# Attention on one core: scores and values ahead of the look-ahead maxima in TensorE's program

### What does this kernel compute?

```
q = rotary(h @ Wq + bq); k = rotary(h @ Wk + bk); v = h @ Wv + bv
attn = einsum('bikgd,bjkd->bkgij', qg, k) * scale
attn = where(causal, attn, finfo.min)
p = softmax(attn.astype(float32), axis=-1).astype(dt)
out = einsum('bkgij,bjkd->bikgd', p, v).reshape(b, t, H * D)
x = x + ga * (out @ Wo)
...
x = x + gb * soft_mixture_of_experts(layernorm(x) * (1 + cb) + sb)
```

### What was edited?

The loop over the steps issues the same instructions in another order: scores of step u + 2, values of step u - 2, the pieces of maxima of step u, and last, as before, a row or a turn. Only TensorE's program is changed.

```diff
                     for u in range(UT + LAG):
+                        if u + 2 < UT:
+                            scores(u + 2)
+                        if u >= LAG:
+                            values(u - LAG)
                         for kind, i in (ITEMS_AT[u] if u < UT else []):
                             if kind == "unit":
...
                                 ring_free((kind, i))
                                 score_rows(n // G, n % G, *MAX_UNITS[i % NA], RING_BANK[kind, i]).then_inc(a_ps, 1)
-                        if u + 2 < UT:
-                            scores(u + 2)
-                        if u >= LAG:
-                            values(u - LAG)
                         for kind, i in (ITEMS_AT[u] if u < UT else []):
                             if kind == "row":
```

### What does the profiler show before the change?

One profiled execution on the slowest core, in us unless ns is written; L12 is line 12 of the kernel. 1 busy time (PEld: TensorE's weight loads), 2 busy tenths in 40 slices (PEclk: granted clock), 3 DMA queues, 4 the chain that ended last, 5 costly groups with the idle time before them and its releaser, 6 DMA issues.

```text
span 3160.0 us, 60475 instructions
## 1 busy us (share of the span) xinstructions
PE 2563.9 (81%) x21048; PEld 1429.4 (45%) x21048; DVE 1985.8 (63%) x2981; ACT 1147.3 (36%) x1648; POOL 1182.8 (37%) x937
## 2 busy tenths in 40 slices
PE   6487888888716999998966878888873499999898
PEld 4442455555403555534433345555541255554344
DVE  3558999999685333323635889999977633332354
ACT  1130466667413332322212136666660432332221
POOL 0032687786521000003732248787752200000365
PEclk9579999999968999978987889999997799998799
DMA  4221000000200111123442100000012011111243
GB/s 178 95 67 47 20 17 12 12 3 2 104 30 34 50 66 50 50 67 96 149 124 88 41 26 12 14 16 2 2 55 80 27 57 50 50 66 57 88 122 125
DMA packets 106775, 177.79 MB, mean 56 GB/s; under 512 B 15365, under 2 KB 61446, under 8 KB 104230
## 3 DMA queue, kind: packets, MB, share of 16 engines
q1 hardware_dynamic: 106246, 170.38, 16.4%
q10 hardware_dynamic: 288, 4.19, 0.3%
HBM read 109.39 MB, written 65.01 MB: 55 GB/s over the span
## 4 chain that ended last, share of the span: by engine, by line
PE 54%; DVE 18%; issue 16%; ACT 3%; POOL 3%; DMA 2%; DVEq 2%; SPq 0%; ACTq 0%; POOLq 0%
PE ps L1517 11%; PE ps L1540 11%; DVE row_max L1024 7%; PE ps L1618 4%; PE ps L1621 4%; PE ps L1619 4%; PE ps L1362 3%; PE ps L1426 3%; PE ps L1404 2%; ACT p L756 2%; DVE row_max L1083 2%; PE ps L1598 2%; PE ps L1597 2%; DVE p_lo L1049 2%; PE ps L1530 2%
## 5 line engine op out<-in xcount | busy, mean ns | idle before, releaser
L756 ACT ACTIVATE p<-ps 128x1024 f32<-128x1024 f32 (+2 forms) x640 | 569.2, 895 | 294.3 <-PE ps L1426 288.8
L622 POOL TENSOR_TENSOR p_lo<-p 128x1024 f16<-128x1024 f32 (+2 forms) x328 | 567.7, 1739 | 188.8 <-ACT p L756 188.1
L665 POOL TENSOR_TENSOR o_th<-o_th,mu_l 128x512 f32<-128x512 f32 x128 | 194.0, 1542 | 1037.8 <-DMA o_th<-logits_scratch 1037.4
L1024 DVE TENSOR_REDUCE row_max<-ps 128x1 f32<-128x512 f32 (+1 forms) x960 | 524.3, 597 | 18.4 <-PE ps L1362 18.2
L1362 PE MATMUL ps<-k_stack,q_stack 96*128 96x512 f16 (+3 forms) x1280 | 401.2, 363 | 165.7 <-DVE row_max L1024 106.7
L1049 DVE TENSOR_TENSOR p_lo<-p 128x1024 f16<-128x1024 f32 (+2 forms) x312 | 396.1, 1285 | 31.7 <-ACT p L756 31.4
L1404 PE MATMUL ps<-q_stack,k_stack 97*128 97x512 f16 (+3 forms) x1280 | 363.7, 354 | 35.8 <-ACT p L756 28.4
L1426 PE MATMUL ps<-v_stack,p 128*128 128x65 f16 x4352 | 353.8, 195 | 17.5 <-POOL p_lo L622 14.2
L1426 PE MATMUL ps<-v_stack,p_lo 128*128 128x65 f16 x4352 | 352.9, 194 | 0.0
L1426 PEld LDWEIGHTS ps<-v_stack,p 128*128 128x128 bf16 x4352 | 309.1, 98 | 86.7 <-POOL p_lo L622 23.5
L1207 DVE TENSOR_TENSOR o_tl<-ps,o_tl 128x512 f16<-128x512 f32 x128 | 85.5, 689 | 380.3 <-ACT o_tl L810 380.3
(11 more groups left out here) (221 smaller groups left out, 4340.1 us busy)
## 6 DMA issues: line engine op xcount, KB each, us to landing
logits_scratch<-l_st SPq DMA_DIRECT2D x64, 512.0 KB, 3.7
o_th<-logits_scratch SPq DMA_DIRECT2D x128, 256.0 KB, 3.2
q_stack<-qk_scratch SPq DMA_DIRECT2D x96, 128.0 KB, 2.9
qk_scratch<-o_tl SPq DMA_DIRECT2D x40, 256.0 KB, 2.2
x_scratch<-xf SPq DMA_DIRECT2D x32, 256.0 KB, 2.0
w_sb<-in_L_ffn_W_dram SPq DMA_DIRECT2D x32, 256.0 KB, 3.0
o_th<-in_L_ffn_W_dram SPq DMA_DIRECT2D x32, 256.0 KB
mu_h<-x_scratch SPq DMA_DIRECT2D x8, 1024.0 KB, 8.0
```

The source lines that it names most:

```text
L622: pool.tensor_tensor(p_lo[:, u % 4, 0:w], p32[:, u % 4, 0:w], p_hi[:, u % 4, 0:w], ALU.subtract).then_inc(lo_pool, 1)
L756: act.activation(p32[:, u % 4, 0:w], scores_of(u, w), ACT.Exp, scale=SM_SCALE).then_inc(exp_done, 1)
L1024: dve.reduce_max(row_max[:, i, p:p + 1], ps[:, RING_BANK["unit", w], 0:cols], AX.X).then_inc(a_max, 1)
```

### How long did it take before?

| | us |
|---|---|
| median of 3 runs (3150.07 to 3156.84) | 3152.54 |
| the profiled execution, and its span | 3161.85, 3160.0 |
| TensorE busy in the span | 2563.9 |
| VectorE busy | 1985.8 |
| ScalarE busy | 1147.3 |
| GpSimd busy | 1182.8 |

### What did the forecast say?

The prediction bounded the gain by VectorE's waits, 11.5 us per entry, 23 us in all. About 6 us won, less 4 us for turns, start and end cancelling, gave 2 us of gain: 3150.5 us, range 3141 to 3164 us.

### What happened to the run time?

Run time went up by 2.9%.

The kernel after takes 3245.27 us (median of 4 runs, 3241.87 to 3248.43) against 3153.21 us before: a ratio of 1.0291, 95% interval 1.0274 to 1.0309. It is slower by 92 us, far outside the predicted range.

The account below looks back on a forecast made before the run.

Parts of the forecast that it names:

- The step that failed: Heads 0 to 11 of each entry: no instruction is added or removed, so only VectorE's idle time could be won.
- ceiling on the gain: Stretch with maxima: no more than VectorE's 11.5 us of waits per entry, 23 us in all, could be won.
- the order merely rotates: Steady cycle: scores, values and maxima keep their cycle, maxima of step u following its values; no size of its own.
- The gain from low halves that find their exponential ready: VectorE's low halves in the stretch with maxima: most of 3.0 us of waits goes, about 6 us over both entries.
- Turns and rows: Steps that turn outputs: the turn waits for a bank behind the maxima, 0.25 us for each of 16, 4 us lost.
- strongest way to the slower side: All 40 steps with turns or rows: exponentials, then maxima, held up about 0.5 us each, 20 us, 3173 us; slower 0.19.
- The start: Start of the stretch: first maximum stands behind the first exponential and a third set of scores, some 1.5 us lost.
- the return at the end of the stretch: End of the stretch: heads 12 to 15 start a step further on, giving back the some 1.5 us lost earlier.

### Why was the prediction wrong?

- **The main cause of the 92 us.** The new order of TensorE runs the attention one step ahead of the maxima. VectorE's program did not change, so its low halves (the part of the exponentials that the 16-bit copy lost) came one step later against the attention, to moments when GpSimd was in the middle of a low half of its own. VectorE then stands until GpSimd's instruction ends: a 128x1024 low half took 2.71 us instead of 1.22, ending 1.08 us after GpSimd's. Over the run VectorE's 312 low halves took 458.8 us instead of 396.1. Three runs show it as the cause: with TensorE's order untouched and only VectorE's maxima moved ahead of its low halves, the kernel took 3241.78 us; and with GpSimd's low halves cut to 8 columns, TensorE's orders before and after the change differed by 15.3 us only (3112.11 and 3127.37), with low halves of 1082 and 1081 ns.
- **The step that failed** was that the new order changes only waits. The forecast took VectorE's low halves, 111.9 us in the stretch of the first batch entry where maxima are computed, as work of fixed length, put a change of that length at nothing without a reason, and summed only the idle time around it; the length grew by 62.7 us over the run. No instruction was added, but an instruction's length in the record holds its wait for GpSimd: in that stretch the mean went from 1168 to 1490 ns. The forecast's ceiling on the gain, the 11.5 us of idle time per entry, fails for the same reason. The trace of before could have told it: 128x384 low halves have a mean of 709 ns there, while single ones took 0.55 us, so collisions were already inside the busy time (61.5 us over the run, against the kernel with GpSimd's low halves cut).
- **The reading that the order merely rotates, with the attention one step ahead of the maxima,** held: taking VectorE's attention work one step earlier as well brought the low half back to 1277 ns. What was missed is that GpSimd's work hangs on the attention and VectorE's on both, so a shift of one step changes which of them meet.
- **The gain from low halves that find their exponential ready** came nearly as forecast: of 3.0 us of waits ahead of low halves in the first entry's stretch 2.3 went, where the forecast had most of the 3.0. It is small beside the rest.
- **Turns and rows.** The forecast named a lasting cost: the turns of finished outputs and the rows of finished maxima now stand in TensorE's order right behind the pieces of maxima and wait for a bank. It put the turns at 4 us and the rows at nothing, and both at 20 us in its strongest way to the slower side (3173 us). With GpSimd's low halves cut, all that the new order costs by other ways is 15.3 us. The four heads that turn outputs hold about 5 us of it, near the forecast; the 18 ordinary heads hold about 7 us, some 0.4 us each, and the first head of each entry about 1 us. So the turns were not mis-sized by much, the ordinary heads' cost was left out, and the slower side came by another way. That the 0.4 us are the rows' is likely but not shown alone. In another phase the same mechanism costs more: with VectorE's attention work moved a step earlier as well, putting rows and turns back right behind the values took the time from 3197.0 to 3171.27 us.
- **The start** was forecast to lose 1.5 us. The first maximum starts at 344.6 us instead of 339.9, but VectorE's wait of 2.69 us for its first exponential is gone and the low half behind it takes 0.55 us instead of 1.76, so that by the sixth pair of maxima (352.07 and 352.89 us) the kernel is 0.8 us behind. This term was not what failed.
- **What stays open:** the 13 us by which the kernel with both corrections (VectorE's attention work a step earlier, rows and turns right behind the values) is still slower than before, of which the four heads with turns hold about 10; what the ordinary heads wait for; and the return at the end of the stretch that the forecast expected, which was not measured.

### What carries over to other kernels?

Where VectorE and GpSimd share one kind of work with two inputs in SBUF, as the low halves here, the phase between their programs is part of the cost, and reordering a third engine moves it (here by 92 us of 3153). Before forecasting a reorder, compare one instruction's shortest and mean time, lay both engines' timelines side by side, and shift one against the other by the step that the change makes. A busy engine is not evidence of fixed work: look for records that end a constant time after another engine's (here 1.08 us).

### What was not expected of the hardware?

GpSimd waits as well as it makes VectorE wait: its low halves grew from 1739 to 1951 ns in the mean. In the kernel after, one that started at 428.92 us, inside a low half of VectorE's, took 2.88 us instead of 1.89 and ended 1.76 us after VectorE's. Nor is it only work with two inputs in SBUF that grows: in the kernel before with VectorE's maxima moved ahead of its low halves, VectorE's 128x16 negations of finished maxima, with one input, went from 525 to 1123 ns in the mean; one of them started inside a low half of GpSimd and ended with it (411.86 and 411.83 us). With VectorE's reciprocals of the row sums one step earlier in the kernel after and nothing else, GpSimd waited less (35.5 us instead of 130.9 for them) and the kernel took 3308.42 us, 63 us more than the kernel after, as VectorE's low halves rose to 516.0 us: here an engine that waited less for one thing met another more. The maxima, read from PSUM by VectorE, kept 597 to 602 ns in the kernels before and after, whatever GpSimd did, GpSimd's low halves cut to 8 columns included.
